# Second attention by groups of four heads: scores as 32-row products on the array's row tiles

## The chip, the cores and the metric

One Trainium2 chip, one core. The metric is the device time of one execution in microseconds (us), the median of several runs. The engines are named as the profile names them: PE (TensorE matmul) with PEld (its weight loads), DVE (VectorE), ACT (ScalarE), POOL (GpSimd) and SP (SyncE, which issues DMAs here).

## What the kernel computes

A block of four layers over x of 4 batches x 512 tokens x 128 channels, in fp32, with a context of 32 keys for each batch. Cut to what matters:

```
x = x + xattn0(layernorm(x), ctx, mask)      # 4 query heads of 32, one shared kv head, rope, masked softmax
x = x + moe0(layernorm(x))                   # 32 experts 128->32->128, relu, argmax routing
x = x + xattn1(layernorm(x), ctx, ctx)       # 16 heads of 8
x = x + moe1(layernorm(x))                   # 8 experts 128->512->128, relu squared, argmax routing

def xattn1(q, k, v):                         # the layer that changes
    qh, kh, vh = heads16(q @ w_q.T + b_q), heads16(k @ w_k.T + b_k), heads16(v @ w_v.T + b_v)
    attn = softmax(einsum('bhqd,bhkd->bhqk', qh, kh) / sqrt(8))
    return einsum('bhqk,bhkd->bhqd', attn, vh) reshaped @ w_o.T + b_o
```

So for each batch the second attention has 512 tokens, 16 heads of 8 channels and 32 keys: 512 x 16 x 32 scores.

## The kernel before

The core works on one batch per stage and on four batches at once, each in another layer. `pipeline(step)` calls `step(a, b, c, d)` seven times: batch a is in the first attention, b in the first expert layer, c in the second attention, d in the routing of the second expert layer. Batch 0 to 3 passes the second attention (c) in the third to sixth step, in the profile at 71 to 107, 107 to 147, 147 to 182 and 182 to 219 us. After the steps the kernel runs the slot tiles: tokens sorted by expert are stored to DRAM by an indirect DMA (POOL), loaded back in tiles of 128 (SP) and multiplied by their expert's weights, in two groups of two batches and 15 tiles each. Twelve tiles of the first group stand beside the last steps (`spare(...)`): tiles 0 to 7 in the step in which c is batch 3, tiles 8 to 11 in the step in which d is.

Each engine has its own program, written out by hand: within a step the order of the calls is the order on the engine, and semaphores tie engines together. No planner moves anything. What stands behind a waiting instruction on an engine waits with it.

Tokens are tiled by 128: tile j (0 to 3) holds 128 of the batch's 512. The second attention (helpers named `...1`) goes token tile by token tile. q1 holds the queries, channels on partitions (128 = 16 heads x 8) and tokens along the row. kblk1 (L137, built on POOL at L311 to L314 from the keys and the mask head16) holds for each batch 16 x 32 columns: for head h the keys' channels of that head, all other partitions zero. One product of 128 tokens by 512 columns then gives a token tile's scores for all heads (L1023):

```
mm(bank[tile_bank[j]][:], q1[:, cols(j)], flat(kblk1[:, c])).then_inc(sem["scores_psum1"], 1)
```

Each token tile has its PSUM bank (tile_bank, L223: 5, 6, 7, 1) for all that follows. Bank 1 is also that of batch d's routing, so tile 3's scores wait until the ranks are read. For tile j the steps are: `scores1` (PE), `softmax1` (DVE: max over the keys, subtract), `exp1` (ACT), `probs_t1` (PE: four 128x128 transposes; ACT: copy to pt1), `values1` (PE: for each of four groups of four heads one product with vblk1, 32 value columns and 4 columns of ones for the sums, 36 in all), `normalise1` (DVE: reciprocal, multiply into o1), `out_t1` (PE: one transpose; ACT: copy to ot1), `out1` (PE: product with w_o) and `residual1` (DVE: add to x, into xd). sh1, ex1, pt1, o1 and ot1 have two buffers each, used in turn. In PE's step (L1064 on) scores1(0) and (1) stand behind the router of batch d, scores1(2) behind the first attention's scores, scores1(3) behind the ranks; the later parts of the four tiles are interleaved with the first expert layer's `up0` and `down0`, with `spare` and with batch a's first attention. In DVE's step residual1(0) stands ahead of batch d's slot tables (`slot_starts`, `slot_experts`, `slot_rows`), and residual1(3) is the last before x_c, the result of the first expert layer.

All products are helpers' (`mm` L893, `transposes` L903), so the profile shows them under these lines, told apart by the tiles: `bank<-kblk,q` are the second attention's scores, `bank<-kblk,qr` the first one's, `bank<-vblk,pt` the second one's values, `bank<-cst,ex` the transposes of its probabilities, `bank<-cst,o` (L1041) those of its output, `bank<-pk,ot` its output products. `bank<-xt_b,w` and `bank<-ht,w` are the first expert layer's.

Of the kernel before, what the change touches and what calls it, by code (L numbers as in the profile page):

```python
# [66 lines left out]
PV, OT, OUT = slice(0, NG1 * VW), slice(144, 272), slice(272, 400)  # L67
# [30 lines left out]
def build(nc, consts, pack0, pack1, ctx_in, mask_in, x_in, w1_in, w2_in, fc_in, proj_in, out):  # L98
    xs_dram = nc.dram_tensor("sorted_tokens", (EMPTY_TILE + P, ROW), F32, kind="Internal").ap()

    with ExitStack() as ctx:
# [35 lines left out]
        kblk1 = sb("kblk1", [P, NB, H1, KEYS])  # L137
# [45 lines left out]
        o1, ot1 = (sb(n, [P, 2, P]) for n in ("o1", "ot1"))  # L183
# [39 lines left out]
        tile_bank = [5, 6, 7, 1]  # L223
# [67 lines left out]
        def _(pool):  # L291
# [13 lines left out]
            def prepare_layer1():  # L305
# [30 lines left out]
            def step(a, b, c, d):  # L336
# [62 lines left out]
        def _(act):  # L399
# [22 lines left out]
            def step(a, b, c, d):  # L422
# [18 lines left out]
                def exp1(j):  # L441
                    if CC:
                        act.wait_ge(sem["shift_ready1"], NJ * c + j + 1)
                        nc.scalar.activation(ex1[:, j % 2], sh1[:, j % 2], ACT.Exp, scale=HD1 ** -0.5).then_inc(  # L444
                            sem["exp_ready1"], 1)

                def probs_t1(j):
                    if CC:
                        evacuate(pt1[:, j % 2], bank[tile_bank[j]][:], "pt_psum1", NJ * c + j + 1, "pt_ready1")
# [38 lines left out]
                out_t1(0)  # L488
# [3 lines left out]
                out_t1(1)  # L492
# [3 lines left out]
                out_t1(2)  # L496
# [3 lines left out]
                out_t1(3)  # L500
# [27 lines left out]
        def _(dve):  # L528
# [59 lines left out]
            def prepare_layer1():  # L588
# [5 lines left out]
                nc.vector.tensor_copy(vblk1[:, :, :, H0 * HD1:VW], spread(spread(C["head4"], 1, NB), 2, NG1))  # L594
                nc.vector.tensor_copy(notsel[:], spread(C["notsel"], 2, EH0)).then_inc(sem["notsel_ready"], 1)
# [97 lines left out]
            def step(a, b, c, d):  # L693
# [8 lines left out]
                def softmax1(j):  # L702
                    if not CC:
                        return
                    s = heads(bank[tile_bank[j]][:], H1)
                    dve.wait_ge(sem["scores_psum1"], NJ * c + j + 1)
                    link(reduce(max1[:, j % 2], s, ALU.max), "C")
# [579 lines left out]
```

## Time and profile before

| | |
|---|---|
| median of 3 runs | 283.25 us (283.08 to 283.62) |
| profiled execution, first to last instruction | 282.5 us, 4329 instructions; 0.75 us below the median run |
| PE busy | 228.3 us, 81% (1264 instructions) |
| PEld busy | 161.0 us, 57% |
| DVE busy | 162.6 us, 58% |
| ACT busy | 111.5 us, 39% |
| POOL busy | 91.5 us, 32% |
| mean granted PE clock | 0.938 |

Busy time of an engine is the union of its instructions' times as the profiler gives them; a matmul's end is modelled. The profile gives no time for the execution beyond the span, so the difference to the median of the runs is taken as what lies around it. A timeline row gives the start, the time from the first start to the last end of the instructions merged into it, and in brackets how long the engine was idle before and which engine's work ended that.

### The profile page before, as it was taken

Reading aid. Unit: us, or ns where it says so; the run is one execution under the profiler, and the core shown is the slowest. Engines: PE = TensorE matmul, PEld = TensorE weight load, DVE = VectorE, ACT = ScalarE, POOL = GpSimd, SP = SyncE. Lnnn points to the kernel's source line nnn. Section 1 sums busy time; section 2 is a strip of 40 time slices with the busy share of each in tenths; the row PEclk is TensorE's granted clock in tenths of the full one; section 3 lists DMA queues with packets and bytes.
Section 4 is the critical chain, followed back from the end, with each engine's and each line's share of the span. In section 5 each row is a group of like instructions: output and inputs, shape, how many; then the busy total and the mean of one; then the engine's idle time right before and its main releaser. Section 6 shows DMA issues by size and latency. Waiting matters only on the chain.

```text
span 282.5 us, 4329 instructions
## 1 busy us (share of the span) xinstructions
PE 228.3 (81%) x1264; PEld 161.0 (57%) x1264; DVE 162.6 (58%) x563; ACT 111.5 (39%) x210; POOL 91.5 (32%) x107
## 2 busy tenths in 40 slices
PE   0783279977999987899969998678999696999970
PEld 0362154434455762456744556455888595899960
DVE  3697740346745679377657365493866584255540
ACT  1101012332345433425423335335665354477730
POOL 4047200121301114301346025053362477145451
PEclk9998557999999999999997999999999979799996
DMA  6992000000000000000020007244010044223300
GB/s 210 414 424 114 0 0 2 0 0 0 0 2 0 2 0 2 0 0 0 2 76 0 0 19 206 71 115 112 26 62 25 5 139 131 74 79 95 81 14 0
DMA packets 9975, 17.68 MB, mean 63 GB/s; under 512 B 1857, under 2 KB 7621, under 8 KB 9698
## 3 DMA queue, kind: packets, MB, share of 16 engines
q1 hardware_dynamic: 7314, 8.18, 9.7%
q10 hardware_dynamic: 720, 5.55, 4.8%
q0 software_dynamic: 1920, 3.69, 4.1%
q8 instruction: 11, 0.18, 0.3%
q14 instruction: 10, 0.08, 0.1%
HBM read 12.01 MB, written 6.31 MB: 65 GB/s over the span
## 4 chain that ended last, share of the span: by engine, by line
PE 64%; DVE 20%; ACT 5%; issue 3%; POOL 3%; DMA 2%; SPq 0%; ACTq 0%; DVEq 0%; POOLq 0%
PE bank L893 56%; PE bank L903 6%; DMA pk<-pack 2%; POOL kblk L312 1%; DVE xn_c L633 1%; DVE sh L538 1%; DVE max L541 1%; DVE xn_d L633 1%; PE bank L949 1%; DVE st_B L622 1%; DVE st_A L622 1%; ACT pt L403 1%; DVE x_b L538 1%; POOL pn L368 1%; DVE xn_b L633 1%
## 5 line engine op out<-in xcount | busy, mean ns | idle before, releaser
L331 POOL DMA_INDIRECT out<-x_a x30 | 29.5, 982 | 40.4 <-DVE x_a L644 38.4
L893 PE MATMUL bank<-xt_b,w 128*128 128x512 f32 x64 | 36.4, 652 | 2.8 <-ACT oht L403 2.8
L893 PE MATMUL bank<-ht,w 128*128 128x512 f32 x64 | 33.2, 603 | 0.0
L403 ACT ACTIVATE ht<-bank,pk 128x512 f32<-128x512 f32 x32 | 21.9, 683 | 22.4 <-PE bank L893 22.3
L541 DVE TENSOR_REDUCE max<-bank 128x16 f32<-128x512 f32 x20 | 13.6, 681 | 21.9 <-PE bank L893 21.8
L381 POOL DMA_INDIRECT sorted_tokens<-row,pos x16 | 15.9, 991 | 16.9 <-DVE pos L658 12.4
L444 ACT ACTIVATE ex<-sh 128x512 f32<-128x512 f32 x16 | 10.1, 630 | 26.9 <-DVE sh L538 26.7
L893 PEld LDWEIGHTS bank<-vblk,pt 128*128 128x128 f32 x128 | 15.9, 193 | 3.5 <-ACT pt L403 2.0
L893 PEld LDWEIGHTS bank<-xt_b,w 128*128 128x128 f32 x64 | 11.6, 204 | 10.7 <-issue 7.9
L893 PE MATMUL bank<-vblk,pt 128*128 128x36 f32 x128 | 15.9, 270 | 1.6 <-ACT pt L403 1.6
L403 ACT ACTIVATE pt<-bank 128x512 f32<-128x512 f32 x20 | 11.8, 591 | 13.1 <-PE bank L903 13.1
L538 DVE TENSOR_TENSOR x_a<-slot_in,bank 128x128 f32<-128x128 f32 x30 | 8.6, 286 | 13.7 <-PE bank L893 13.5
L893 PE MATMUL bank<-kblk,q 128*128 128x512 f32 x32 | 16.0, 608 | 0.2 <-ACT q L403 0.2
L295 POOL TENSOR_TENSOR rstd_C<-var_C,cst 128x4 f32<-128x4 f32 x4 | 4.1, 1026 | 33.2 <-DVE var_C L627 33.2
L893 PEld LDWEIGHTS bank<-ht,w 128*128 128x128 f32 x64 | 10.7, 191 | 7.1 <-issue 6.4
L893 PE MATMUL bank<-xt_A,w0s 128*128 128x512 f32 x16 | 11.5, 811 | 3.6 <-ACT xt_A L403 2.7
L538 DVE TENSOR_TENSOR sh<-bank,max 128x512 f32<-128x512 f32 x20 | 13.8, 691 | 0.7
L355 POOL TENSOR_TENSOR qr<-qcos,qsin 128x512 f32<-128x512 f32 x4 | 5.1, 1274 | 28.0 <-DVE qsin L538 28.0
L893 PE MATMUL bank<-slot_t,x_a 128*128 128x128 f32 x96 | 13.4, 282 | 0.9 <-ACT slot_t L403 0.7
L893 PEld LDWEIGHTS bank<-slot_t,x_a 128*128 128x128 f32 x96 | 11.7, 191 | 2.6 <-ACT slot_t L403 1.5
L295 POOL TENSOR_TENSOR rstd_B<-var_B,cst 128x4 f32<-128x4 f32 x4 | 4.1, 1014 | 28.2 <-DVE var_B L627 28.2
L368 POOL TENSOR_TENSOR pn<-ex,inv 128x512 f32<-128x512 f32 x4 | 4.2, 1046 | 26.3 <-DVE inv L823 26.3
(207 smaller groups left out, 510.7 us busy)
## 6 DMA issues: line engine op xcount, KB each, us to landing
slot_in<-sorted_tokens SPq DMA_DIRECT2D x30, 128.5 KB, 2.0
fc<-fc_in ACTq DMA_DIRECT2D x1, 2048.0 KB, 10.6
proj<-proj_in ACTq DMA_DIRECT2D x1, 2048.0 KB, 15.7
sorted_tokens<-empty_row SPq DMA_DIRECT2D x13, 128.5 KB
w<-w_in ACTq DMA_DIRECT2D x2, 512.0 KB, 5.7
x_a<-x_in SPq DMA_DIRECT2D x1, 768.0 KB, 7.8
cst<-consts SPq DMA_DIRECT2D x1, 695.0 KB, 6.7
pk<-pack SPq DMA_DIRECT2D x1, 577.0 KB, 5.4
```

The source lines that it names most:

```text
L295: nc.gpsimd.tensor_tensor(s["rstd"][:], s["var"][:], C["minus_half"], ALU.pow).then_inc(sem[f"rstd_ready_{name}"], 1)
L331: nc.gpsimd.indirect_dma_start(out=out_rows, out_offset=bass.IndirectOffsetOnAxis(ap=down[:, r, D:].bitcast(U32), axis=0), in_=down[:, r, ...
L368: nc.gpsimd.tensor_tensor(heads(pn0[:], NJ * H0), heads(ex0[:], NJ * H0), spread(inv0[:], 2, KEYS), ALU.mult).then_inc(sem["probs_ready0"], 1)
L381: nc.gpsimd.indirect_dma_start(out=xs_dram, out_offset=bass.IndirectOffsetOnAxis(ap=pos[:, d * NJ + j:d * NJ + j + 1], axis=0), in_=row[:, ...
L403: nc.scalar.activation(dst, src, func, **kw).then_inc(sem[ready], 1)
L444: nc.scalar.activation(ex1[:, j % 2], sh1[:, j % 2], ACT.Exp, scale=HD1 ** -0.5).then_inc(sem["exp_ready1"], 1)
L538: return nc.vector.tensor_tensor(dst, a, b, op)
L541: return nc.vector.tensor_reduce(dst, src, AX_X, op)
L622: last = nc.vector.bn_stats(s["st"][:, j], x[:, j])
L633: last = nc.vector.tensor_scalar(dst[:, j], x[:, j], s["mv"][:, j, 0:1], s["rstd"][:, j:j + 1], ALU.subtract, ALU.mult)
L893: return nc.tensor.matmul(dst, lhsT, rhs, start=start, stop=stop)
L903: last = nc.tensor.transpose(dst[:, cols(j)], src[:, cols(j)], ident)
```

## The change

The second attention is cut by groups of four heads (32 channels, 32 partitions) instead of by token tiles. Group g takes the queries and keys of partitions 32g to 32g + 31 only. kblk1 shrinks to four heads' columns for each batch: partition p holds its key channel in the columns of its head's place in the group, built by one POOL operation with a mask head_in, which DVE reduces from head16. A score product is now 32 rows by 128 tokens by 128 columns, sixteen for each batch; a group's four token tiles fill one bank. `scores1(0, 1, 2)` stands where scores1(0) and (1) stood and takes the three groups in turn for each token tile; scores1(3) stays where it was. Softmax, exponential, transposes and values then go group by group with as many and as large operations as before. `normalise1(g)` writes the group's 32 columns of o1 for all tokens. `out_t1`, `out1` and `residual1` are no longer called four times but once, at the place of the fourth call, with four transposes, one ACT copy of 512 columns, four products and one DVE addition of 512 columns. The semaphore x_ready1 counts one for each batch.

```
-        kblk1 = sb("kblk1", [P, NB, H1, KEYS])
+        head_in = sb("head_in", [P, H0])
+        kblk1 = sb("kblk1", [P, NB, H0, KEYS])
...
-        o1, ot1 = (sb(n, [P, 2, P]) for n in ("o1", "ot1"))
+        o1 = sb("o1", [P, NJ, P])
+        ot1 = sb("ot1", [P, SEQ])
...
-        tile_bank = [5, 6, 7, 1]
+        group_bank = [5, 6, 7, 1]
+        OT1, OUT1 = 6, 7
...
-                for b in range(NB):
-                    last = nc.gpsimd.tensor_tensor(kblk1[:, b], spread(key1[:, b * KEYS:(b + 1) * KEYS], 1, H1),
-                                                   spread(C["head16"], 2, KEYS), ALU.mult)
-                last.then_inc(sem["kblk1_ready"], 1)
+                nc.gpsimd.tensor_tensor(kblk1[:], spread(key1[:].rearrange("p (b k) -> p b k", b=NB), 2, H0),
+                                        spread(spread(head_in[:], 1, NB), 3, KEYS), ALU.mult).then_inc(
+                    sem["kblk1_ready"], 1)
...
-                    pool.wait_ge(sem["x_ready1"], NJ * c)
+                    pool.wait_ge(sem["x_ready1"], c)
...
-                def out_t1(j):
-                    if CC:
-                        evacuate(ot1[:, j % 2], bank[tile_bank[j]][:, OT], "ot_psum1", NJ * c + j + 1, "ot_ready1")
+                def out_t1():
+                    if CC:
+                        evacuate(ot1[:], bank[OT1][:], "ot_psum1", c + 1, "ot_ready1")
...
+                reduce(head_in[:], C["head16"].rearrange("p (g h) -> p h g", g=NG1), ALU.max)
...
-                def residual1(j):
+                def residual1():
                     if not CC:
                         return
-                    if j == 0:
-                        dve.wait_ge(sem["xcb_ready"], c + 1)
-                        if c >= 2:
-                            dve.wait_ge(sem["rows_kept"], c - 1)
-                    dve.wait_ge(sem["out_psum1"], NJ * c + j + 1)
-                    tt(xd[:, c % 2, j], xcb[:, j], bank[tile_bank[j]][:, OUT], ALU.add).then_inc(sem["x_ready1"], 1)
+                    dve.wait_ge(sem["xcb_ready"], c + 1)
+                    if c >= 2:
+                        dve.wait_ge(sem["rows_kept"], c - 1)
+                    dve.wait_ge(sem["out_psum1"], c + 1)
+                    tt(xd[:, c % 2], xcb[:], bank[OUT1][:].rearrange("p (j d) -> p j d", j=NJ), ALU.add).then_inc(
+                        sem["x_ready1"], 1)
...
-                residual1(0)
...
-                residual1(1)
...
-                residual1(2)
...
-                residual1(3)
+                residual1()
...
-                def scores1(j):
+                def scores1(*groups):
...
-                    mm(bank[tile_bank[j]][:], q1[:, cols(j)], flat(kblk1[:, c])).then_inc(sem["scores_psum1"], 1)
+                    for j in range(NJ):
+                        for g in groups:
+                            own = slice(g * P // NG1, (g + 1) * P // NG1)
+                            last = mm(bank[group_bank[g]][:, cols(j)], q1[own, cols(j)], flat(kblk1[own, c]))
+                            if j == NJ - 1:
+                                last.then_inc(sem["scores_psum1"], 1)
...
-                def out_t1(j):
+                def out_t1():
                     if CC:
-                        pe.wait_ge(sem["o_ready1"], NJ * c + j + 1)
-                        nc.tensor.transpose(bank[tile_bank[j]][:, OT], o1[:, j % 2], ident).then_inc(sem["ot_psum1"], 1)
+                        pe.wait_ge(sem["o_ready1"], NG1 * (c + 1))
+                        transposes(bank[OT1], flat(o1[:]), NJ, "ot_psum1")
...
-                def out1(j):
+                def out1():
                     if CC:
-                        pe.wait_ge(sem["ot_ready1"], NJ * c + j + 1)
-                        mm(bank[tile_bank[j]][:, OUT], ot1[:, j % 2], A1["o1"]).then_inc(sem["out_psum1"], 1)
+                        pe.wait_ge(sem["ot_ready1"], c + 1)
+                        for j in range(NJ):
+                            last = mm(bank[OUT1][:, cols(j)], ot1[:, cols(j)], A1["o1"])
+                        last.then_inc(sem["out_psum1"], 1)
...
-                scores1(0)
-                scores1(1)
+                scores1(0, 1, 2)
                 down0(2)
...
-                scores1(2)
                 spare(3)
...
-                out_t1(0)
                 values1(1)
...
-                out1(0)
-                out_t1(1)
                 values1(2)
...
-                out1(1)
-                out_t1(2)
                 values1(3)
...
                 down0(6)
-                out1(2)
-                out_t1(3)
+                out_t1()
...
-                out1(3)
+                out1()
```

## Rows read from the trace of the kernel before

**Rows 1.** Busy time by stretch: length, engines' busy us (instructions), clock, DMA
```profile
71.00:107.00 36.00, 34.06 (x165) 20.84 (x162) 23.06 (x76) 15.75 (x28) 6.40 (x6) 1.00 0.00 1
```

**Rows 2.** Timeline of PE, batch 0: start, length, operation, count [idle before]
```profile
80.36 1.88 PE L893 MATMUL bank<-kblk,q 128*128 128x512 f32 x4
...
83.15 1.05 PE L893 MATMUL bank<-kblk,qr 128*128 128x128 f32 x8
...
84.04 1.02 PE L893 MATMUL bank<-kblk,q 128*128 128x512 f32 x2
...
86.83 0.60 PE L903 MATMUL bank<-cst,ex 128*128 128x128 f32 x4
...
87.27 1.02 PE L893 MATMUL bank<-xt_b,w 128*128 128x512 f32 x2
...
88.78 1.02 PE L893 MATMUL bank<-kblk,q 128*128 128x512 f32 x2
...
89.65 0.98 PE L893 MATMUL bank<-vblk,pt 128*128 128x36 f32 x8
...
90.46 1.10 PE L893 MATMUL bank<-ht,w 128*128 128x512 f32 x2
...
91.94 0.98 PE L893 MATMUL bank<-vblk,pt 128*128 128x36 f32 x8
```

**Rows 3.** Timeline of PE and DVE, batch 1's stage, 107 to 147 us
```profile
115.88 0.66 PE L903 MATMUL bank<-cst,xn_d 128*128 128x128 f32 x4 [0.85 <-DVE xn_d L633]
...
127.83 0.25 DVE L823 RECIPROCAL inv<-sum 128x16 f32<-128x16 f32 x1
...
128.35 0.19 DVE L538 TENSOR_TENSOR rank<-bank,cst 128x32 f32<-128x32 f32 x1 [0.27 <-PE bank L893]
...
132.77 1.08 PE L893 MATMUL bank<-vblk,pt 128*128 128x36 f32 x8 [0.68 <-ACT pt L403]
```

**Rows 4.** Timeline of DVE and PE, batch 2's stage, 147 to 182 us
```profile
165.96 0.19 DVE L538 TENSOR_TENSOR rank<-bank,cst 128x32 f32<-128x32 f32 x1 [2.21 <-PE bank L893]
...
177.52 0.33 PE L1041 MATMUL bank<-cst,o 128*128 128x128 f32 x1 [0.84 <-DVE o L538]
...
181.69 0.66 PE L903 MATMUL bank<-cst,yt 128*128 128x128 f32 x4 [0.47 <-ACT yt L403]
```

**Rows 5.** Timeline of DVE, PE and ACT, batch 3's stage, 182 to 219 us
```profile
196.15 0.69 DVE L541 TENSOR_REDUCE max<-bank 128x16 f32<-128x512 f32 x1 [1.79 <-PE bank L893]
...
200.84 0.66 PE L903 MATMUL bank<-cst,ex 128*128 128x128 f32 x4 [0.57 <-ACT ex L444]
...
205.74 0.33 PE L1041 MATMUL bank<-cst,o 128*128 128x128 f32 x1 [0.68 <-DVE o L538]
...
216.25 0.28 ACT L403 ACTIVATE ot<-bank 128x128 f32<-128x128 f32 x1
...
217.11 0.29 DVE L538 TENSOR_TENSOR x_d<-x_c_bias,bank 128x128 f32<-128x128 f32 x1 [0.57 <-PE bank L893]
```

**Rows 6.** Chain of work that ended last, at 238 us: start, us, what
```profile
237.92 2.21 issue
```

**Rows 7.** Timeline of DVE and ACT, batch 0's stage
```profile
81.42 0.69 DVE L541 TENSOR_REDUCE max<-bank 128x16 f32<-128x512 f32 x1 [4.56 <-PE bank L893]
...
89.73 0.59 ACT L403 ACTIVATE pt<-bank 128x512 f32<-128x512 f32 x1
```

**Rows 8.** Timeline of POOL and DVE in the prelude, 20 to 25 us
```profile
20.02 4.17 POOL L312 TENSOR_TENSOR kblk<-key,cst 128x512 f32<-128x512 f32 x4 [0.90 <-DVE key L597]
...
23.08 0.25 DVE L823 RECIPROCAL inv<-sum 128x16 f32<-128x16 f32 x1
...
24.15 1.04 POOL L368 TENSOR_TENSOR pn<-ex,inv 128x512 f32<-128x512 f32 x1
```

**Rows 9.** Timeline of DVE, the end of batch 0's stage
```profile
106.97 0.28 DVE L538 TENSOR_TENSOR x_d<-x_c_bias,bank 128x128 f32<-128x128 f32 x1
107.17 0.68 DVE L538 TENSOR_TENSOR x_c<-x_b,bank 128x512 f32<-128x512 f32 x1
```

More of the change, by code:

```diff
@@ L711, in softmax1, with normalise1 @@
                         sem["shift_ready1"], 1)
[L713 removed]
+                def normalise1(g):
                     if not CC:
                         return
[L717 to L719 removed]
+                    pv = bank[group_bank[g]][:, PV].rearrange("p (j v) -> p j v", j=NJ)
+                    dve.wait_ge(sem["pv_psum1"], NG1 * c + g + 1)
+                    link(nc.vector.reciprocal(inv1[:, g % 2].rearrange("p (j h) -> p j h", j=NJ),
@@ L789, in step @@
                 if DD:
-                    dve.wait_ge(sem["x_ready1"], NJ * (d + 1))
+                    dve.wait_ge(sem["x_ready1"], d + 1)
                     norm_stats(SD, d, "D", 1.0, LN_EPS, xd[:, d % 2])
@@ L1014, in down0 @@
                     mm(bank[4][:], w2[:, k], ht[:, k], k == 0, False)
-                def scores1(j):
+                def scores1(*groups):
                     if not CC:
                         return
-                    if j == 0:
+                    if 0 in groups:
                         pe.wait_ge(sem["q1_ready"], c + 1)
-                    if j == 3 and DD:
+                    if 3 in groups and DD:
                         pe.wait_ge(sem["ranks_read"], d + 1)
-                    mm(bank[tile_bank[j]][:], q1[:, cols(j)], flat(kblk1[:, c])).then_inc(sem["scores_psum1"], 1)
@@ L1025, in probs_t1 @@
-                def probs_t1(j):
+                    for j in range(NJ):
[4 more added lines that the diff above has]
+                                last.then_inc(sem["scores_psum1"], 1)
+                def probs_t1(g):
                     if CC:
-                        pe.wait_ge(sem["exp_ready1"], NJ * c + j + 1)
-                        transposes(bank[tile_bank[j]], ex1[:, j % 2], NG1, "pt_psum1")
@@ L1030, in values1 @@
-                def values1(j):
+                        pe.wait_ge(sem["exp_ready1"], NG1 * c + g + 1)
+                        transposes(bank[group_bank[g]], ex1[:, g % 2], NJ, "pt_psum1")
+                def values1(g):
                     if not CC:
                         return
-                    pe.wait_ge(sem["pt_ready1"], NJ * c + j + 1)
-                    for g in range(NG1):
-                        last = mm(bank[tile_bank[j]][:, g * VW:(g + 1) * VW], pt1[:, j % 2, cols(g)], vblk1[:, c, g])
+                    pe.wait_ge(sem["pt_ready1"], NG1 * c + g + 1)
+                    for j in range(NJ):
+                        last = mm(bank[group_bank[g]][:, j * VW:(j + 1) * VW], pt1[:, g % 2, cols(j)], vblk1[:, c, g])
@@ L1057, in ranks1 @@
                     last.then_inc(sem["rank_psum"], 1)
-                def out1(j):
+                def out1():
                     if CC:
-                        pe.wait_ge(sem["ot_ready1"], NJ * c + j + 1)
-                        mm(bank[tile_bank[j]][:, OUT], ot1[:, j % 2], A1["o1"]).then_inc(sem["out_psum1"], 1)
+                        pe.wait_ge(sem["ot_ready1"], c + 1)
+                        for j in range(NJ):
+                            last = mm(bank[OUT1][:, cols(j)], ot1[:, cols(j)], A1["o1"])
+                        last.then_inc(sem["out_psum1"], 1)
                 spare(0)
@@ L1151, in step @@
                 down0(6)
[L1152 to L1153 removed]
+                out_t1()
                 if B:
```

40 lines of the change are left out of this document (16 added, 24 removed).

## The prediction

> **What bounds the kernel now.** I read the busy time by stage first, then the TensorE (PE) timeline of one stage, then what each wait in the later stages ends on. The reader is to see three things. In the stage from 71 to 107 us PE is busy 34.06 of 36 us [rows 1]: there, time taken off PE is time gained, until another engine is late. The score products are back to back in that stream: two of the four follow each other from 80.36 us, another starts at 84.04, the last takes 88.78 to 89.65, 0.87 us for each [rows 2]. In the later stages PE waits for the other engines: 0.85 and 0.68 us in the stage of batch 1 [rows 3], 0.84 and 0.47 in that of batch 2 [rows 4], 0.57 and 0.68 in that of batch 3 [rows 5]. There a saved PE microsecond counts only as far as the engine it waits for moves too. After 219 us the chain runs through the last batch's rows: PE idles 2.21 us for the first slot tile of the second group [rows 6], so only what brings batch 3's rows earlier shortens the end.
>
> The profiled execution spans 282.5 us; the median of the runs is 283.25, so 0.75 lies around the span. I sum changes of the span and add them to the median.
>
> **Price of a 32-row product.** Per batch four products of 512 columns (4 x 0.87 = 3.48 us) become sixteen of 128 columns: twelve in turn on three row tiles, and later four on one. No row of before has a product on a row tile. What bounds one from both sides:
> - Four full-array products of 128 columns take 83.15 to 84.04, 0.222 each [rows 2]. Nothing overlapping, twelve cost 2.67 us.
> - Four products of only 36 columns, each with its own 128-column weights, take 89.65 to 90.46, 0.2025 each [rows 2]: nearly as long for a quarter of the columns, so the loads set the pace. If loads of different row tiles queue behind each other, twelve cost 2.43.
> - Four transposes, one record each, take 86.83 to 87.27, 0.11 each [rows 2]. An fp32 product is two records (x8 for four). [...]
> - Three products wholly side by side: four rounds of 0.222, 0.89.
>
> I take 0.111, nearest the transposes, which also pair one 128-column load with one pass in 0.11 us. The fourth group has one row tile to itself: 4 x 0.222 = 0.89 against 0.87, nothing won.
>
> Entering and leaving the row-tile form may empty the array. The nearest row: a group of four transposes occupies 0.60 from first start to last end, but the next work starts 0.44 after it [rows 2]; the 0.16 of overlap is what an emptied array would lose. I take 0.1, bounds 0 and 0.16, four times a batch: 0.2 around the first three groups, 0.2 around the fourth. [...]
>
> So the PE stream gains 2.61 - 1.33 - 0.2 = 1.05 us ahead of the first attention's scores, and loses 0.2 at the fourth group. VectorE (DVE) starts its first softmax when group 0 is whole, now the tenth of twelve products: 10 x 0.111 + 0.1 = 1.21 us after the start instead of 0.87, so 0.35 later. Now it starts at 81.42 [rows 7].
>
> [...]
>
> **Stage by stage.**
>
> Prelude (batch 0 of the first attention): GpSimd (POOL) builds the key blocks in four operations, 4.17 us from 20.02, and the probabilities pn start behind them at 24.15, though inv was done at 23.08 + 0.25 = 23.33 [rows 8]. One operation is left, about 1.04, over by about 21.3; pn then follows inv. The new head_in reduction on DVE has 128x16 inputs and stands ahead of the keys; priced by the reciprocal over 128x16 (0.25), it moves inv to 23.58. 24.15 - 23.65 = **0.5 gained**; bounds 0 and 0.75.
>
> Batch 0 (71 to 107): the second group's values waited for PE, not for ScalarE's (ACT) copy: pt ends at 90.32 [rows 7], PE came at 91.94 [rows 2]. PE now comes at 91.94 - 1.05 + 0.2 - 0.11 (a transpose of o moved away) = 91.0; pt at 90.32 + 0.35 = 90.7. So PE still decides, 0.9 gained up to x_b. One x_d of 0.20 leaves DVE ahead of xn_b: 0.2 more. At the end the four x_d are one 512-column operation: 0.68, as x_c takes, against the 0.20 between the last x_d and x_c [rows 9], 0.5 lost, and it counts because PE waits for xn_d next (0.85 at 115.88) [rows 3]. **0.6 gained.**
>
> Batch 1 (107 to 147): DVE is late already. It runs from the first softmax through the routing argmax, the second softmax and the first attention's sums to inv at 128.08, and takes the ranks at 128.35 [rows 3]; only 0.27 stands between. PE gets to the ranks earlier and finds DVE 0.35 late: 0.1 lost, so the wait of 0.68 at 132.77 grows by what PE saved. The four transposes of o now stand together ahead of the last expert products, 0.1 to 0.2 more before the logits. **0.3 lost.**
>
> Batch 2 (147 to 182): DVE waits 2.21 for PE's ranks at 165.96 [rows 4], so here all 1.0 of PE counts. Then the waits: PE stood 0.84 at 177.52 for o, because DVE ran its slot tables only after an x_d that waited for PE. Neither that transpose nor that x_d stands there now; the transposes come two products later. And 0.47 before the last transposes (ACT yt) is filled by the output products moved there. 1.0 + 0.84 + 0.47 = 2.3, less 0.1 for the larger x_d: **2.2 gained**. This is the largest term, and half of it does not need row tiles.
>
> Batch 3 (182 to 219): DVE's first softmax starts at 196.15 as soon as PE is done, and PE waits 0.57 at 200.84 for the exponential behind the second [rows 5]. So nothing is gained from the three groups, the 0.35 is lost, and 0.2 at the fourth group's switches. The new tail is four transposes (+0.33), one copy of 0.6 instead of 0.28 (+0.32), four output products (+0.67) and an x_d of 0.68 instead of 0.28 (+0.4): 1.7 longer. Against it the wait of 0.68 at 205.74 goes, and three transposes and three output products leave the stream ahead of it, 3 x 0.33: 1.7 earlier. If ACT's or DVE's tile work holds PE back, that cover is gone and the 1.7 stands. **0.5 lost.**
>
> The copies pt, the transposes of the probabilities and the values keep number and size; POOL's wait on x_ready1 only counts otherwise. Removed copies of o on ACT lie beside PE: nothing.
>
> Sum: -0.5 - 0.6 + 0.3 - 2.2 + 0.5 = -2.5, so 280.7 us.
>
> **Rivals.**
> 1. Three products wholly side by side (0.074 each): PE saves 0.45 more, DVE starts only 0.1 late. Stages: -0.5, -1.0 (ACT's pt decides now), 0, -2.6, +0.3 = -3.8, **279.4**. For it: three tiles, three banks. [...]
> 2. The weight loads queue (0.2025 a product, or 0.222): PE saves nothing, and group 0 is whole 10 x 0.2025 + 0.1 - 0.87 = 1.25 us later, which DVE's chain hands on in batches 1 (less the 0.27, and 0.2 for the logits) and 3 (with 0.2 at the fourth group). Batch 0 has 0.1 from PE, 0.2 less and 0.5 more on DVE; batch 2 keeps the two waits, less 0.3 on PE and DVE. Stages: -0.5, +0.4, +1.2, -1.0, +1.4 = +1.5, **284.7**, slower; at 0.222 about 285.3. From 2.5 gained at 0.111 to 1.5 lost at 0.2025, a product costs nothing net at about 0.17 us: above it the change is slower. For it: the 36-column row. Against it: those loads all go to the same rows of the array.
> 3. The tail of batch 3 finds no cover (up to 1.7 more on the way to the last rows): 280.7 + 1.7 = **282.4**, and near the bound of what counts as faster. For it: PE's tile work there hangs on ACT and DVE, as the waits in rows 5 show.
> 4. The products don't run as row tiles at all: then it is the 0.222 end of rival 2.
>
> **How the numbers follow.** Forecast 0.32, rival 1 0.22, rival 2 with 4 0.30, rival 3 0.16. The predicted time is the forecast's, 280.7; its own range is 279.8 to 281.8. Both signs hold much of the chance, so the range goes from below rival 1 (278.4) to just above rival 2 (284.9). A measurement tells 0.2%, 0.57 us, from no change, so faster means under 282.7. Faster: forecast, rival 1 and half of rival 3, 0.62; within: the rest of rival 3 and a little of rival 2, 0.10; slower: 0.28.
>
> **What would show it.** The first score group: from the first product's start to the next expert product, 1.3 to 1.5 us if right, 0.9 to 1.1 for rival 1, 2.4 or more for rival 2. The first DVE max 0.3 to 0.4 later after the first score product than now. POOL's pn starting right behind inv. No PE wait ahead of the transposes of o in batch 2, and PE's wait before batch 1's second values grown. The forecast is wrong if the twelve products take over 2 us, or if batch 2's stage does not shrink most.

## The result and the profile after

The changed kernel takes 281.14 us (median of four runs, 280.97 to 281.34) where the kernel before, run beside it, took 283.44 (283.08 to 283.90): a ratio of 0.9917, 95% interval 0.9896 to 0.9938. The forecast was 280.7. The profiled execution spans 279.5 us where that of before spanned 282.5. In the later runs many executions of the same kernels took 1 to 6 us longer than the fastest, mostly at a lower granted clock (mean 0.90 to 0.93 in the slowest of each kernel, 0.92 to 0.94 in the fastest), and the ratios below leave the slowest of them out.

First the page of the changed kernel: busy us of each engine (share of the span, instructions), and the shares of the chain that ended last.

```profile
PE 223.9 (80%) x1360; PEld 162.5 (58%) x1360; DVE 160.8 (58%) x552; ACT 110.3 (39%) x198; POOL 88.7 (32%) x104
...
PE 58%; DVE 24%; issue 7%; ACT 5%; POOL 2%; DMA 1%; SPq 0%; ACTq 0%; DVEq 0%; POOLq 0%
```

PE is 4.4 us less busy, the span 3.0 us shorter: part of what was saved became new idle time. The timelines show where. PE in batch 0 of the changed kernel, the stretch that answers to [rows 2]:

```profile
79.50 0.38 PE L890 MATMUL bank<-oht,notsel 128*128 128x512 bf16 x1
79.81 1.17 PE L890 MATMUL bank<-kblk,q 32*128 32x128 f32 x24
80.91 1.12 PE L890 MATMUL bank<-ht,w 128*128 128x512 f32 x2
81.87 0.38 PE L890 MATMUL bank<-mask_row,ones_row 128*128 128x512 bf16 x1
...
86.43 0.60 PE L900 MATMUL bank<-cst,ex 128*128 128x128 f32 x4
86.96 1.15 PE L890 MATMUL bank<-kblk,q 32*128 32x128 f32 x8
88.04 1.08 PE L890 MATMUL bank<-vblk,pt 128*128 128x36 f32 x8
88.95 1.10 PE L890 MATMUL bank<-ht,w 128*128 128x512 f32 x2
...
98.94 0.66 PE L900 MATMUL bank<-cst,xn_b 128*128 128x128 f32 x4 [1.12 <-DVE xn_b L633]
```

Three lines of the kernel before, around its first two score products, give the measure:

```profile
80.14 0.38 PE L893 MATMUL bank<-oht,notsel 128*128 128x512 bf16 x1
...
82.08 1.02 PE L893 MATMUL bank<-ht,w 128*128 128x512 f32 x2
82.94 0.38 PE L893 MATMUL bank<-mask_row,ones_row 128*128 128x512 bf16 x1
```

The notsel product holds the stream for 0.22 us (80.14 to 80.36), so the next work could start at 79.72. The expert product behind the twelve score products starts at 80.91: they hold the stream 1.19 us, where the three full products held it 2.58 (1.72 for two, 0.86 for the third). The fourth group is dearer: the four transposes ahead of it hold 0.44, so it occupies 86.87 to 88.04, 1.17 us in place of 0.87. Behind both visits to the row tiles the next work holds the stream 0.10 longer too: the expert product 0.96 (80.91 to 81.87) where it held 0.86, the values 0.91 (88.04 to 88.95) where they held 0.81. The last line is new: 1.12 us of idle PE ahead of the transposes of the normalised x_b.

The first round of three, as the records that touch 79.80 to 79.85 us show it, products and weight loads:

```profile
79.81 0.39 PE L890 MATMUL bank<-kblk,q 32*128 32x128 f32 x3
79.81 0.20 PEld L890 LDWEIGHTS bank<-kblk,q 32*128 32x128 f32 x3 [0.64 <-ACT q L405]
```

One of these product records is 0.37 us long and one of the loads 0.18: each three start within 0.02 us. From the second round on a round of three starts every 0.11 us; on one tile, in the fourth group, a single record does.

DVE and POOL in the prelude, answering to [rows 8], and DVE's first maximum, answering to [rows 7]:

```profile
19.47 1.15 POOL L314 TENSOR_TENSOR kblk<-key,head_in 128x512 f32<-128x512 f32 x1 [0.99 <-DVE key L597]
23.05 1.05 POOL L370 TENSOR_TENSOR pn<-ex,inv 128x512 f32<-128x512 f32 x1 [2.43 <-DVE inv L823]
...
81.00 0.69 DVE L540 TENSOR_REDUCE max<-bank 128x16 f32<-128x512 f32 x1 [4.79 <-PE bank L890]
```

pn follows inv now, and the first softmax starts 1.19 us after the first score product (1.06 before). The later batches, PE and DVE, answering to [rows 3 to 5]:

```profile
127.06 1.15 PE L890 MATMUL bank<-kblk,q 32*128 32x128 f32 x8 [0.95 <-DVE counts L777]
131.59 1.08 PE L890 MATMUL bank<-vblk,pt 128*128 128x36 f32 x8 [0.99 <-ACT pt L405]
...
163.27 0.19 DVE L537 TENSOR_TENSOR rank<-bank,cst 128x32 f32<-128x32 f32 x1 [0.69 <-PE bank L890]
...
175.04 0.60 PE L900 MATMUL bank<-cst,o 128*128 128x128 f32 x4
...
196.74 0.66 PE L900 MATMUL bank<-cst,ex 128*128 128x128 f32 x4 [1.70 <-ACT ex L446]
...
211.89 1.16 PE L890 MATMUL bank<-pk,ot 128*128 128x128 f32 x8 [0.69 <-ACT ot L405]
...
236.80 0.30 PE L946 MATMUL bank<-cst,slot_in 128*128 128x128 f32 x1 [2.48 <-issue]
```

In batch 1 the saving stops at two waits: a new one of 0.95 for DVE's counts, and 0.99 (0.68 before) for the copy of the probabilities. In batch 2 DVE's wait for the ranks fell from 2.21 to 0.69, and the transposes of o start without the wait of 0.84. In batch 3 the wait for the exponential grew from 0.57 to 1.70. The wait for the first slot tile of the second group is 2.48, 2.21 in [rows 6].

### The profile page after: what moved, and what is told of

It is laid out like the page before. It is cut to its first block, busy times and chain, and to the rows that moved or that the text cites. A ratio compares the mean times of both kernels' runs of the same rounds, so it can differ in the third digit from the quotient of the medians.

```text
span 279.5 us, 4495 instructions
## 1 busy us (share of the span) xinstructions
PE 223.9 (80%) x1360; PEld 162.5 (58%) x1360; DVE 160.8 (58%) x552; ACT 110.3 (39%) x198; POOL 88.7 (32%) x104
## 4 chain that ended last, share of the span: by engine, by line
PE 58%; DVE 24%; issue 7%; ACT 5%; POOL 2%; DMA 1%; SPq 0%; ACTq 0%; DVEq 0%; POOLq 0%
PE bank L890 50%; PE bank L900 6%; DVE sh L537 2%; DVE max L540 2%; DVE xn_d L633 2%; DVE xn_b L633 2%; DVE xn_c L633 1%; DVE st_A L622 1%; DVE st_D L622 1%; POOL pn L370 1%; DMA x_a<-x_in 1%; PE bank L946 1%; DVE st_C L622 1%; DVE st_B L622 1%; DVE x_d L537 1%
## 5 line engine op out<-in xcount | busy, mean ns | idle before, releaser
L890 PE MATMUL bank<-xt_b,w 128*128 128x512 f32 x64 | 35.0, 629 | 2.8 <-ACT oht L405 2.8
L890 PE MATMUL bank<-ht,w 128*128 128x512 f32 x64 | 34.0, 615 | 0.0
L890 PE MATMUL bank<-oht,notsel 128*128 128x512 bf16 x32 | 12.6, 395 | 0.0
```

The costliest lines, as they stand in the source:

```text
L890: return nc.tensor.matmul(dst, lhsT, rhs, start=start, stop=stop)
```

## Where the time went, stretch by stretch

A whole execution also moves with the granted clock (1.00 is full speed). The rows show it at a stretch of batch 2 (length, busy us of PE, PEld, DVE, ACT, POOL, then the granted clock): first the kernel before, then its second profile, then the changed kernel and its second profile.

```profile
150.00:152.00 2.00, 2.00 (x4) 0.81 (x3) 1.80 (x12) 0.69 (x1) 1.66 (x3) 0.53 0.00 0
```
```profile
150.00:152.00 2.00, 2.00 (x4) 0.68 (x4) 1.80 (x11) 0.63 (x1) 1.66 (x3) 0.50 0.00 0
```
```profile
150.00:152.00 2.00, 1.27 (x7) 0.69 (x6) 1.87 (x6) 0.41 (x2) 1.76 (x2) 1.00 0.00 0
```
```profile
150.00:152.00 2.00, 2.00 (x8) 1.13 (x8) 1.87 (x5) 0.69 (x1) 1.78 (x2) 0.76 0.00 0
```

So the experiments are read by stretches: between the start of the one-hot transposes that end a batch on PE, the start of the ranks on DVE, that of x_c, and that of the last instruction, POOL's last store. Where the clock row of a stretch says 1.00, kernels that don't differ in it agree within 0.03 us. In brackets: stretches at a mean clock under 0.98; the last at 0.90 to 0.94 in every kernel.

| us | batch 0 | batch 1 | batch 2 to ranks | ranks to x_c | x_c to last ranks | last ranks to the last instruction |
|---|---|---|---|---|---|---|
| before | 36.44 | 39.86 | (18.77) | 16.50 | 43.34 | 50.01 |
| before, second profile | 36.45 | 39.88 | (18.77) | 16.52 | 43.34 | 50.14 |
| changed | 36.04 | 39.83 | 17.16 | 15.07 | 43.94 | 50.51 |
| changed, second profile | 36.03 | 39.81 | (17.38) | (16.74) | (47.15) | 50.83 |
| only the tail merged | 36.90 | 39.72 | (18.76) | 15.07 | 43.49 | 50.54 |
| products over all rows | 37.03 | 41.07 | 18.66 | 15.07 | (46.52) | (52.05) |
| group by group | 37.14 | 39.81 | (18.48) | 15.06 | 43.94 | 50.58 |
| fourth group over all rows | 35.66 | 39.82 | 17.16 | 15.07 | (45.16) | 50.75 |
| four groups in turn | 35.58 | 39.84 | 17.17 | 15.07 | 43.92 | 50.72 |
| transposes of o late | 36.51 | 39.11 | 17.17 | 15.07 | (45.57) | 50.54 |
| down product early | 35.23 | (41.55) | (17.38) | 15.07 | 43.94 | 50.52 |
| all of these | 34.78 | 38.80 | 17.18 | (16.74) | (45.20) | 50.91 |

The stretch from the first to the second one-hot transposes is left out: it runs at a mean clock of 0.88 to 0.92 and took 29.75 to 31.26 us in kernels that hardly differ there (35.84 at 0.74 in the first profile of the merged tail). (The two profiles of the merged tail agree where both are at 1.00; the second stands here.)

## The experiments

**The changed kernel again** (no edit).

> The changed kernel once more, profiled in a second execution. Of the 3.44 us that batch 2 gave back, about 0.7 stand in a stretch (148 to 152 us) where the kernel before was granted a clock of 0.53 to 0.62 and the changed kernel 1.00. If the clock belongs to what TensorE does in these kernels, this second profile again shows 1.00 from 147 to 182 us and the ranks of batch 2 at 163.3 +- 0.2. If it was chance of that one execution, the stretch may show a low clock and the ranks come about 0.7 later, at 164.0. The time in both cases 281.0 to 281.4 us.

Measured: fastest 281.43 us of four; kernel before beside it, fastest 284.34; ratio 0.9885 (0.9821 to 0.995). The clock was low around 150 us this time, and the ranks came 17.38 us after the one-hot transposes where the first profile has 17.16. So a low clock there came in one of two executions of the changed kernel, and cost 0.22 us, not the 0.7 that I had put down to it.

**The kernel before again** (no edit).

> The kernel before once more, for a second profile of it. Three differences between the first profiles of before and after are open: the clock of 0.53 to 0.62 at 148 to 152 us, the 30.0 us from the one-hot transposes of the first step to those of the second (30.7 after), and the 50.0 us from the last ranks to the last instruction (50.5 after). If they belong to the kernel they stand here again; if they are of one execution, the low clock is elsewhere, the second step is 29.8 to 31.3 as in the runs of changed kernels, and the end 50.5. The stretch from the one-hot transposes of batch 2 to its ranks tells what a low clock there costs: 18.77 with it in the first profile; 18.5 to 18.8 without it means that it cost at most 0.2 of the 3.4 us that batch 2 gave.

Measured: ratio 1.0007 (0.9971 to 1.0042). The low clock at 148 to 152 us stands here again, as does 18.77. At a like clock (means of 0.91 and 0.90) the two kernels take 18.77 and 17.38, so of batch 2's gain up to the ranks in the first pair of profiles (18.77 to 17.16, 1.61) 1.39 is the scores and 0.22 the clock; the merged tail alone leaves this stretch at 18.76. The end is 50.14: the longer end of the changed kernel is not chance of one execution of before.

**Products over all rows** (the keys then take four operations on POOL again, and ot1 shares q1's buffer for room).
```diff
-  own = slice(g * P // NG1, (g + 1) * P // NG1)
-  last = mm(..., q1[own, cols(j)], flat(kblk1[own, c]))
+  last = mm(..., q1[:, cols(j)], flat(kblk1[:, c, g]))   # keys zero outside group g
```

> The changed kernel's groups of four heads and its merged tail, but each score product over all 128 rows with keys that are zero outside the group, so no row tiles; GpSimd builds the keys in four operations again. Theory (row tiles run side by side and that is what makes the groups cheap): 12 products at 0.20 to 0.22 us are 2.4 to 2.7 us in place of 1.19, the fourth group 0.87 in place of 1.17, and the first softmax starts 1.2 to 1.5 later: +0.9 to +1.4 per batch in all four, with the prelude's +0.4 some +4 to +5.5, 285.1 to 286.6. Rival (the merged tail and the prelude made all of the gain and the scores lie beside other work): +0.4, 281.5.

Measured: 289.36 us beside 285.24 for the kernel before, ratio 1.014 (1.0094 to 1.0186): slower than before. Against the changed kernel that is 6.3 us by the result's ratio (0.9917) and 7.3 by that of the changed kernel run beside it (0.9885), where the theory had 5.5 at most. The table has what its clean stretches cost against the changed kernel: +0.99, +1.24, +1.50; the rest stands in batch 3, at a lower clock. Its PE rows in batch 0:

```profile
80.33 2.84 PE L892 MATMUL bank<-kblk,q 128*128 128x128 f32 x24
83.01 1.02 PE L892 MATMUL bank<-ht,w 128*128 128x512 f32 x2
...
88.86 1.06 PE L892 MATMUL bank<-kblk,q 128*128 128x128 f32 x8
89.76 0.98 PE L892 MATMUL bank<-vblk,pt 128*128 128x36 f32 x8
```

Twelve products over the whole array hold the stream 2.68 us, 0.223 each, and the fourth group 0.90. Grouping by heads without row tiles loses; the tiles are what pays.

**Group by group.**
```diff
-  for j in range(NJ):
-      for g in groups:
+  for g in groups:
+      for j in range(NJ):
```

> The changed kernel with the same 32-row products, but a group's four products one after the other on one row tile, then the next group's. Theory (products overlap only where successive ones stand on different row tiles): each takes 0.107 x 2 = 0.21 us as in the fourth group, so 12 take 2.6 + 0.3 in place of 1.19, +1.7 us on TensorE in a batch; the first group is ready no later than now, so the batches that VectorE bounds (1 and 3) hardly move; the batches that TensorE bounds (0 and 2) lose 0.9 to 1.7 each: +1.8 to +3.4, 282.9 to 284.5. Rival (loads of one tile hide as well, the turns do nothing): no change, 281.1. The rival of the forecast in which weight loads queue even over different tiles would also give no change.

Measured: 284.54 beside 285.24, ratio 0.9983 (0.9929 to 1.0037), so +1.9 us against the changed kernel by the result's ratio, +2.8 by that of the run beside it. Batch 1 is unmoved (39.81), batch 0 is 1.10 longer, and batch 2 up to the ranks 1.10 longer too (18.48 against 17.38, both at the lower clock): the theory's direction, at two thirds of its price. Its row in batch 0, and the window view of the kblk products alone (length, PE busy, records touched) early and late in it:

```profile
80.95 2.26 PE L890 MATMUL bank<-kblk,q 32*128 32x128 f32 x24
83.14 1.13 PE L890 MATMUL bank<-ht,w 128*128 128x512 f32 x2
```
```profile
81.15:81.36 0.21, 0.21 (x3) 1.00 0.00 0
...
82.20:82.41 0.21, 0.21 (x8) 1.00 0.29 78
```

The same twelve products on the same tiles take 1.1 us longer out of turn (80.95 to 83.14, against 79.81 to 80.91). But not as long as one after the other: 3 records touch an early window of 0.21 us, 8 a late one. The first products of the next group run beside the last of the one before. The theory's 0.107 is an estimate, what 128 columns take in a score product of 512 (0.86 us in the kernel before, two records of 0.43); on one tile the trace has a record every 0.11 us.

**Four groups in turn** in batches 0 and 2, where a bank is free.
```diff
-  scores1(0, 1, 2)
+  scores1(*((0, 1, 2, 3) if c in (0, 2) else (0, 1, 2)))
```

> The changed kernel, but where a bank is free for it (batches 0 and 2) all four groups stand in turn on the four row tiles, and the fourth group's own round is gone. Theory (as many tiles as there are run side by side): 32 records in 8 rounds of 0.107 and 0.31 for the switches are 1.17, as for three groups, so 1.17 us of TensorE go: -1.0 to -1.2 in batch 0, and 0 to -1.0 in batch 2 whose waits are partly on other engines; -1.0 to -2.2 against the changed kernel. Rival (three is the limit): 32 records / 3 x 0.107 + 0.31 = 1.45, -0.9 in batch 0, and the first softmax 0.3 later. Rival (the fourth round lay beside waits): 0.

Measured: fastest 280.49 us of six, the kernel before 282.77 (no interval). PE in batch 0, and the windows of the kblk products in it, then in the changed kernel (three groups in turn; the fourth alone):

```profile
79.59 1.17 PE L894 MATMUL bank<-kblk,q 32*128 32x128 f32 x32
80.69 1.12 PE L894 MATMUL bank<-ht,w 128*128 128x512 f32 x2
...
89.56 1.08 PE L894 MATMUL bank<-vblk,pt 128*128 128x36 f32 x8 [0.48 <-ACT pt L409]
```
```profile
79.96:80.17 0.21, 0.21 (x20) 1.00 0.00 0
```
```profile
80.18:80.39 0.21, 0.21 (x15) 1.00 0.00 0
...
87.37:87.59 0.22, 0.22 (x4) 1.00 0.00 0
```

Sixteen products take what twelve take, 1.17 from first start to last end: 20, 15 and 4 records touch a window of about 0.21 us on four tiles, three and one. The four records of a round start within 0.02 us, and from the second round on a round starts every 0.11, as with three tiles. The fourth group's own visit is gone, 1.17 us and the 0.10 behind it, but batch 0 gained 0.46 and batch 2 nothing. In batch 0 0.48 became a wait for ACT's copy of the second group's probabilities; with the transposes ahead of the gap running out (0.16) and the values behind it slower by 0.10 it took 0.74, and another 0.07 went with the first group's values. The theory was right on PE and the sum wrong by what was late next.

**Fourth group over all rows.**
```diff
-  own = slice(g * P // NG1, (g + 1) * P // NG1)
+  own = slice(g * P // NG1, (g + 1) * P // NG1) if len(groups) > 1 else slice(0, P)
+  keys = kblk1 if len(groups) > 1 else kblk3   # kblk3: zero outside group 3, one POOL operation more
```

> The changed kernel, but the fourth group's four products over all 128 rows with keys that are zero outside the group (one GpSimd operation more, which ends before the probabilities it stands ahead of are wanted). Theory (a group alone on its row tile gains nothing and pays 0.3 for entering and leaving the tiles): 4 x 0.22 = 0.88 in place of 1.17, -0.3 in batches 0 and 3 and up to that in 1 and 2: -0.5 to -1.0 against the changed kernel. Rival (the 0.3 is not a switch but the first and last load, which full products pay too): no change, within 0.2.

Measured: 283.59 beside 284.69, ratio 0.9923 (0.988 to 0.9967), which tells nothing apart from the changed kernel. By stretches: batch 0 -0.38, batches 1 and 2 nothing, batch 3 not readable. The rows:

```profile
87.53 1.06 PE L893 MATMUL bank<-kblk,q 128*128 128x128 f32 x8
88.43 0.98 PE L893 MATMUL bank<-vblk,pt 128*128 128x36 f32 x8
89.24 1.10 PE L893 MATMUL bank<-ht,w 128*128 128x512 f32 x2
```

0.90 in place of 1.17, and the values behind are back at 0.81 from 0.91: entering and leaving the row tiles costs 0.37 for this visit, 0.27 up to the next work and 0.10 in it, and 0.38 is what batch 0 gave back. For the visit of three groups, 1.19 less eight rounds of 0.11 (0.89 in all, a third of the 2.68 above) leaves 0.30, with the 0.10 behind it 0.40.

**Four key operations on POOL.**
```diff
+  for spot in (pt1[:, 0], pt1[:, 1], ot1[:]):
+      nc.gpsimd.tensor_tensor(spot.rearrange(...), spread(key1...), spread(head_in...), ALU.mult)
   nc.gpsimd.tensor_tensor(kblk1[:], ...)
```

> The changed kernel with four GpSimd key operations ahead of the first step's in place of one (three of them into buffers that are free at that time), so the second attention's later stages are those of the changed kernel. The forecast took the prelude at -0.5 us, so by it the time rises by 0.5, to 281.6. By the traces the GpSimd product of probabilities moves about 0.7 to 1.1 us, but the granted clock rises at 46.1 us in both profiles whatever came before it, so half is taken back: +0.3 to +0.4, 281.45 to 281.55. If the clock rose a fixed time after TensorE's work, +0.7 or more, 281.85. If the prelude was hidden in the first place, 281.1.

Measured: 283.54 beside 285.24, ratio 0.992 (0.9865 to 0.9975); fastest 281.91, against 281.43 for the changed kernel on the same chip. pn starts at 23.51 instead of 23.05, and the first one-hot transposes 26.92 us after the first qcos instead of 26.31 and 26.22 in the two profiles of the changed kernel (27.02 and 26.86 before): 0.6 to 0.7 of prelude. From the second one-hot transposes to the last ranks the stretches are those of the changed kernel (36.03, 39.83, 17.16, 15.07 and 43.92). What of the prelude reaches the end can't be told from 0.5 in the fastest times.

**Only the tail merged**, on the kernel before (scores and values by token tile; ot1 shares q1's buffer).
```diff
-  out_t1(j), out1(j), residual1(j)   # four of each, between other work
+  out_t1(), out1(), residual1()      # once, at the place of the fourth
```

> The kernel before with its tiles, scores and four key operations, and only the tail merged as in the change: one round of four transposes of o, one evacuation, one round of output products, one residual addition. By the forecast's working this part is worth: batch 2 -1.2 to -1.3 (the waits of 0.84 and 0.47 in front of the single transposes of o go), batch 1 +0.2 to +0.6 and batch 0 0 to +0.3 (the larger addition stands ahead of x_c, and the four transposes ahead of the router's product), so -0.4 to -1.0, 282.4 to 282.9 on the scale of 283.3 for the kernel before. Rival (the tail is what made the gain, the scores hardly count): -2 or more. Rival (the tail costs, and the scores pay for it): 0 or more.

> The kernel before with the merged tail alone, once more, since the clock was low in batch 0 of its first profile. By the first: from the ranks of batch 2 to its x_c 15.07 in place of 16.50 (-1.43), batch 1 between one-hot transposes 39.69 in place of 39.86. If the merged tail takes cover away in batch 0 (the single transposes of o filled a wait for the normalised x_b that the changed kernel shows as 1.12 us idle), batch 0 is 36.9 or more in place of 36.44; if not, 36.3 to 36.5. The time -1.0 to -1.4 against the kernel before.

Measured: ratio 0.9946 (0.9917 to 0.9974) and 0.996 (0.9925 to 0.9995). In the first profile batch 0 ran at a clock of 0.93 and can't be read. The second has batch 0 +0.46, batch 1 -0.15, ranks to x_c -1.43, batch 3 +0.15 and the end +0.4: -0.6 in all. Batch 2's two waits are wholly the tail's, as forecast. The price stands in its PE row in batch 0, where the kernel before had the single transposes and products of o:

```profile
98.75 0.98 PE L889 MATMUL bank<-vblk,pt 128*128 128x36 f32 x8
100.85 0.66 PE L899 MATMUL bank<-cst,xn_b 128*128 128x128 f32 x4 [1.12 <-DVE xn_b L632]
```

The same 1.12 us as in the changed kernel: the work moved to the tail had been lying beside DVE's normalisation.

**Down product early.**
```diff
+  down0(6)
   transposes(bank[0], flat(xn_b[:]), NJ, "xt_psum_B")
-  down0(6)
```

> The changed kernel, but the down product of hidden block 6 (0.86 us, its input is there by then) stands ahead of the transposes of the normalised x_b instead of behind them. Theory (the merged tail took the work away that lay beside VectorE's normalisation, so TensorE idles 1.12 us there in batch 0 and 0.47 in batch 1, and the router's product waits behind the same work): -0.86 in batch 0 and -0.4 to -0.47 in batch 1, nothing in batches 2 and 3: -1.2 to -1.3 against the changed kernel. Rival (the end of these batches hangs on VectorE's argmax and x_c, not on the router's product): -0.3 or less.

Measured: 282.66 beside 284.78, ratio 0.99 (0.9859 to 0.9941). Batch 0 -0.81 against -0.86 expected; the idle PE is 0.19 instead of 1.12:

```profile
98.01 0.66 PE L900 MATMUL bank<-cst,xn_b 128*128 128x128 f32 x4 [0.19 <-DVE xn_b L633]
```

So the lost cover is real, and other work can fill it. Batch 1 had a mean clock of 0.92 in this profile and tells nothing.

**Transposes of o late** in batches 0 and 1.
```diff
-  out_t1()                     # ahead of the router's product
   ... logits_psum0 ...
-  out1()
+  out_t1()
   transposes(bank[4], yt, NJ, "y_psum0")
+  out1()
```

> The changed kernel, but in batches 0 and 1 the four transposes of o stand behind the router's product instead of ahead of it, and the output products behind the transposes of y. Theory (batch 1 lost 0.64 because the merged transposes, 0.43 to 0.45 long, stand ahead of the router's product, whose argmax the one-hot transposes wait for 1.2 us): batch 1 -0.4 and batch 0, which TensorE bounds, 0; -0.3 to -0.45 in all. Rival (it is the larger residual addition, which stands ahead of x_c on VectorE): no change or up to +0.4, since that addition now comes later.

Measured: 283.96 beside 284.69, ratio 0.9932 (0.9886 to 0.9978). Batch 1 -0.72, more than expected; batch 0 +0.47, not expected. In batch 0 PE has no idle time behind the router's product, and there the output products now wait 0.25 for ACT's copy of o. The rest lies around that gap: the transposes of y ahead of it hold the stream to their end, 0.60 where they held 0.44 with work behind them, and the transposes of o and the output products hold 0.07 more.

**All of these**: four in turn in batches 0 and 2, the fourth group over all rows in 1 and 3, the down product early, and the late transposes in batch 1 alone.

> The changed kernel with what the runs so far point to: four groups in turn in batches 0 and 2, the fourth group's products over all 128 rows in batches 1 and 3, the down product of block 6 ahead of the transposes of x_b, and in batch 1 the transposes of o behind the router's product. If the gains add: batch 0 -0.46 - 0.86 = -1.3, batch 1 -0.47 - 0.7 = -1.2 at most, batch 2 0, batch 3 0 to -0.3: -2.5 to -2.8 against the changed kernel, 278.3 to 278.6. If the two moves in batch 1 shorten the same path and a new wait takes part of batch 0's: -1.5 to -2.0, 279.1 to 279.6.

Measured: 281.73 us beside 284.78 for the kernel before, ratio 0.9894 (0.985 to 0.9939); 278.3 to 279.6 was expected. By stretches batch 0 is 1.26 and batch 1 1.03 shorter than in the changed kernel, near the sum expected, and the rest no shorter. The whole time doesn't show it: the interval overlaps the changed kernel's, and the two never ran side by side. That this version beats the change is likely by the trace and not shown.

## Why the prediction came out, and which terms were off

- **The price of a row-tile product was wrong.** I took 0.111, an estimate of mine that no run shows. Full products measure 0.223. With three tiles in turn the three records of a round start within 0.02 us and a round every 0.11, two rounds for three products: 0.074 each, rival 1's price. By my own sign, too, the first score group is rival 1's: 1.10 us from its first product to the next expert product, where I had 1.3 to 1.5 and rival 1 0.9 to 1.1. Four tiles did four in the time of one. Only on one tile does a single record start every 0.11 us. Rival 2, queueing loads, falls with the same rows: the loads of three tiles start within 0.02 us too, and it needs 2.43 us where 1.19 was measured, or 0.89 without the switches. Rival 4 falls with their form, 32*128.
- **The switches were under-priced**: 0.37 to 0.40 a visit, where I had 0.2 with bounds of 0 and 0.32. Of this 0.27 to 0.30 stands ahead of the next work and 0.10 in it. That the array empties no run shows. What the trace of the changed kernel shows is the starts: the first round comes 0.09 later than the next work could (79.81 against 79.72), the second round 0.21 behind the first where the others follow 0.11 apart, and the expert product 0.21 behind the last round: 0.09 + 0.10 + 0.10. Together the two errors left PE 1.27 us ahead behind the third full product's place, where I had 1.05, and DVE 0.13 late, where I had 0.35. I had also put the 1.05 ahead of the first attention's scores, but the third full product stood behind them (84.04 in [rows 2]): at those scores PE is only 0.41 ahead, counted from the one-hot transposes (82.09 - 70.24 against 83.15 - 70.89). At the second group's values, with the fourth visit paid, PE is 0.96 ahead (90.33 - 70.24 against 91.94 - 70.89), as in my working: there the errors cancel.
- **That rival 1's price did not give rival 1's time** (279.4) is due to the dearer switches and the next waits, and one of these I had not seen. Batch 0 was to gain 0.6 and gained 0.40: the scores brought 0.86 (36.90 to 36.04), but the merged tail took 0.46 back, the cover for DVE's normalisation of x_b. I had charged batch 0 with 0.5 for the larger x_d instead; that charge didn't show, since PE's wait for xn_d at 114.56 is 0.84 us, as before.
- **Batch 1** was to lose 0.3 and lost nothing (39.86 to 39.83), though the wait that I named did grow (0.68 to 0.99); the rest of what PE saved went into the 0.95 for DVE's counts ahead of the fourth group, which I had not named. The tail gave 0.15 there. The x_c of this batch does come 0.64 later against the batch before, but PE's next batch hangs on the one-hot transposes.
- **Batch 2** was to gain 2.2: 1.0 from the scores and 1.31 from the waits, less 0.1. Measured 1.39 and 1.43, 2.8 with 0.22 of clock left out. The mechanism stands: the two waits went, and the scores' term was too small.
- **Batch 3** was to lose 0.5 and lost 0.60: 0.15 in the tail, 0.45 behind the scores, where PE's wait for the exponential grew by 1.13. Rival 3 (the tail finds no cover, +1.7) is refuted by the 0.15.
- **The prelude** was to gain 0.5: pn starts 0.46 and 0.65 earlier after the first qcos in the two profiles of the changed kernel, and the first one-hot transposes 0.64 to 0.71 earlier, all at a mean clock of 0.72 to 0.74. Where the clock was lower the same prelude took longer: 27.48 us at 0.69 in the run group by group, where the two profiles of before have 27.02 and 26.86.
- **The end** was to be unchanged and is 0.4 to 0.9 longer in every kernel with the merged tail (1.9 to 2.0 with products over all rows, at a lower clock). Its cause is open: the scatter follows the last ranks by 2.15 us in both kernels, and behind it PE waits for the slot tile, 2.48 us, 2.95 with the tail alone and 2.21 and 2.09 in the two profiles of before. This wait is not all of it: the second profile of the changed kernel has only 1.98 and the longer end, 50.83, and of the 0.50 in the first pair 0.19 lies ahead of the first slot tile's product and 0.31 behind it.

These terms sum to -0.7 - 0.4 - 0.0 - 2.8 + 0.6 + 0.45 = -2.9, where the medians differ by 2.3. The two profiles themselves are 3.0 apart (282.5 and 279.5 us). Two stretches that the sum leaves out cancel there: the first qcos starts 0.65 earlier (13.83 and 13.18), and the step before 70 us, whose clock differs from run to run, is 0.71 longer (30.04 and 30.75; in the second pair of profiles it is 0.32 shorter, 30.62 and 30.30). The rest is mostly that the span and the median of the kernel before don't belong together: a span of 282.5 stands beside a time of 284.3 in the second profile of before, and in all runs on record but one a time is 1.6 to 1.9 above its span. By that estimate the execution in the first profile took 284.1 to 284.4, 0.7 to 1.0 more than the median of 283.44, and 3.0 less that is 2.0 to 2.3. So the 0.75 us that I took for the time around the span was no measure of it; the forecast does not change by it, as the sum was added to the median.

The total was met by errors of both signs: the tiles and batch 1 came out better than forecast, the switches, the lost cover and the end worse. That they come so near to each other is luck.

## What to carry to other kernels

Cut a product with a short contraction into row tiles only where several tiles can stand in turn: a group alone on its tile paid 0.37 us for the switch and gained nothing, while a fourth group in turn with three others was free. Before merging small operations into one at the end, look for what they had been lying beside: here they filled 1.12 us of another engine's normalisation, and moving one other product there gave 0.81 back. And compare kernels by stretches between fixed instructions at equal granted clock: they repeat within 0.03 us, where whole executions of one kernel differed by several.

## What the runs showed of the hardware

- Products on three and four row tiles started together, those of a round within 0.02 us, and so did their weight loads: 24 fp32 records in 1.17 us, 32 in 1.17 us, 8 on one tile in 1.15. On one tile, 32 rows were as slow as 128 (a record each 0.11 us), and a load record of 128 columns took 0.18 to 0.19 us with 32 rows and with 128. In the kernel before, a record of the 36-column values started every 0.11 us too, and their loads of 128 columns, 0.19 each, kept PEld busy 0.75 of 0.80 us:

```profile
89.60:90.40 0.80, 0.80 (x9) 0.75 (x7) 0.00 (x0) 0.72 (x2) 0.00 (x0) 1.00 0.00 0
```

- A visit to the row tiles between products of the full array cost 0.37 us with one tile and 0.40 with three: 0.27 and 0.30 ahead of the next work and 0.10 in it. The values behind an idle PE, after the gap of 0.48 with four groups in turn, paid the same 0.10: they held the stream 0.91 where they held 0.81 in a full stream.
- Products in order of groups overlapped at the seam: 8 records in a window of 0.21 us late in the run of twelve, 3 early.
- The granted clock rose at different times in executions whose code up to there is the same but for one POOL operation: PE is busy without a gap from 43 us on in each, and the clock went from 0.50 to 1.00 at about 44 us in the run with the fourth group over all rows, at 45.1 and 46.1 in the two profiles of the changed kernel, after 47 in the run group by group. Windows of the first and the last of these:

```profile
44.00:45.00 1.00, 1.00 (x4) 0.48 (x3) 0.00 (x0) 0.32 (x2) 0.00 (x0) 1.00 0.00 0
```
```profile
46.00:47.00 1.00, 1.00 (x3) 0.63 (x2) 0.00 (x0) 0.38 (x1) 0.00 (x0) 0.50 0.09 16
```
